# Wide score products of causal attention issued in pieces of at most 256 columns

**Profiler page.** The page is one execution under the profiler, slowest core; times in us unless marked ns, Lnnn a source line. Parts: engine busy times, 40 slices in busy tenths (PEclk is TensorE's granted clock), DMA queues, the critical chain, the costliest instruction groups (busy, mean ns, idle before and its releaser), DMA issues.

```text
span 435.3 us, 6446 instructions
## 1 busy us (share of the span) xinstructions
PE 392.8 (90%) x2394; PEld 242.5 (56%) x2394; DVE 287.2 (66%) x770; ACT 219.2 (50%) x289; POOL 161.0 (37%) x274
## 2 busy tenths in 40 slices
PE   9959999998999899979969899999869677999992
PEld 7846666665655566545445366566324355667462
DVE  6665667756777577765667434348139988798575
ACT  7546655654565465545712521263696862324530
POOL 5102223232232322335432002420640987477841
PEclk9979999999999899998988999999999888999997
DMA  2451744275765611200000000000000000000002
GB/s 88 143 137 49 239 141 129 87 243 133 171 152 139 213 54 56 56 1 0 2 2 0 2 1 2 0 2 0 0 1 2 1 0 0 2 0 2 0 26 72
DMA packets 16406, 25.51 MB, mean 59 GB/s; under 512 B 1867, under 2 KB 6219, under 8 KB 16376
## 3 DMA queue, kind: packets, MB, share of 16 engines
q1 hardware_dynamic: 16376, 25.10, 20.6%
HBM read 17.76 MB, written 7.34 MB: 58 GB/s over the span
## 4 chain that ended last, share of the span: by engine, by line
PE 72%; DVE 9%; ACT 8%; POOL 5%; issue 2%; DMA 2%; SPq 1%; POOLq 0%; DVEq 0%; ACTq 0%
PE ps L1380 16%; PE ps L1245 10%; PE ps L1202 10%; PE ps L1388 9%; PE ps L1222 9%; PE ps L1399 3%; PE ps L1213 2%; PE ps L1140 2%; PE ps L1230 2%; DVE negmax L733 2%; PE ps L1254 1%; POOL rstd L406 1%; ACT probs L583 1%; DVE stats L797 1%; PE ps L1468 1%
## 5 line engine op out<-in xcount | busy, mean ns | idle before, releaser
L583 ACT ACTIVATE probs<-ps 128x1024 f32<-128x1024 f32 x80 | 81.8, 1024 | 75.2 <-PE ps L1222 75.0
L1202 PE MATMUL ps<-km,qm 128*128 128x512 f32 (+3 forms) x256 | 71.1, 377 | 4.5 <-DMA km<-qk_stacks 4.4
L386 POOL TENSOR_SCALAR_AFFINE_SELECT probs<-probs 128x256 f32<-128x256 f32 (+1 forms) x80 | 36.3, 453 | 94.3 <-ACT probs L583 94.3
L1222 PE MATMUL ps<-qm,km 128*128 128x512 f32 (+3 forms) x256 | 60.3, 347 | 7.2 <-DVE negmax L733 7.0
L1202 PEld LDWEIGHTS ps<-km,qm 128*128 128x128 f32 x256 | 43.4, 198 | 35.1 <-issue 22.7
L727 DVE TENSOR_REDUCE negmax<-ps 128x2 f32<-128x1024 f32 x32 | 38.9, 1219 | 22.9 <-PE ps L1207 22.8
L1380 PE MATMUL ps<-tiles,rw 128*128 128x512 f32 x96 | 46.0, 620 | 6.2 <-ACT tiles L628 6.2
L1245 PE MATMUL ps<-probs,vx 128*32 128x256 f32 (+3 forms) x512 | 49.3, 457 | 0.6 <-POOL vx L374 0.4
L1222 PEld LDWEIGHTS ps<-qm,km 128*128 128x128 f32 x256 | 38.7, 197 | 9.8 <-DVE negmax L733 7.9
L730 DVE TENSOR_REDUCE negmax<-ps 128x2 f32<-128x768 f32 x32 | 30.6, 955 | 14.4 <-PE ps L1213 13.9
L628 ACT ACTIVATE tiles<-ps 128x512 f32<-128x512 f32 x21 | 12.4, 595 | 49.1 <-PE ps L1254 49.1
(11 more groups left out here) (183 smaller groups left out, 680.0 us busy)
## 6 DMA issues: line engine op xcount, KB each, us to landing
qm<-qk_stacks SPq DMA_DIRECT2D x15, 384.0 KB
qk_stacks<-qk_hi SPq DMA_DIRECT2D x16, 256.0 KB, 5.2
tw_sb<-in_tw SPq DMA_DIRECT2D x8, 512.0 KB, 6.9
km<-qk_stacks SPq DMA_DIRECT2D x60, 48.0 KB
rw<-in_restw SPq DMA_DIRECT2D x4, 664.5 KB, 5.0
qk_stacks<-qk_lo SPq DMA_DIRECT2D x8, 256.0 KB, 5.1
xs<-in_x SPq DMA_DIRECT2D x4, 256.0 KB, 3.4
out<-tiles SPq DMA_DIRECT2D x4, 256.0 KB, 2.3
```

The lines of the kernel that those rows point to most:

```text
L386: pool.affine_select(out=v[:, :, 0:P], in_=v[:, :, 0:P], pattern=[[0, n], [1, P]], compare_op=ALU.is_ge, fill=0.0, base=0, channel_multipl ...
L583: act.activation(probs[:, G % 2, u * UNIT:(u + 1) * UNIT].rearrange("p (a n) -> p a n", a=2), bank(2 * slots["keys", G, u], 2), ACT.Exp, s ...
L1202: pe.matmul(s[:, c:c + w], qm[:, n, 0, i * P:(i + 1) * P], km[:, n * HG + j, 0:w], start=(c % 512 == 0), stop=False)
L1222: last = pe.matmul(s[:, c:c + w], km[:, n * HG + j, i * P:(i + 1) * P], qm[:, n, 1, T - w:T], start=True, stop=True)
```

**Starting point.**

| | before |
|---|---|
| median of three runs | 434.24 us |
| the profiled execution's own time | 437.08 us |
| its span | 435.3 us |
| TensorE matmul busy | 392.8 us (90%), 2394 products |
| TensorE weight load busy | 242.5 us (56%), 2394 loads |
| VectorE / ScalarE / GpSimd busy | 287.2 / 219.2 / 161.0 us |
| query scores, line 1202 | 256 products, 71.1 us busy |
| key scores, line 1222 | 256 products, 60.3 us busy |
| chain of waits: share of TensorE | 72% |
| chain of waits: lines 1202 and 1222 | 10% and 9% |
| mean granted TensorE clock | 0.955 |

**Reference program.**

```python
B, T, C = x.shape                      # 4, 512, 128
c_kv = x @ W_dkv.T
q = (x @ W_dq.T @ W_uq.T).reshape(B, T, nh, hs).transpose(0, 2, 1, 3)   # nh 16, hs 8
q_lat = jnp.einsum('bhtd,hdl->bhtl', q, k_eff)
attn = jnp.einsum('bhtl,bsl->bhts', q_lat, c_kv) / math.sqrt(hs)
attn = jnp.where(causal_mask[None, None], -jnp.inf, attn)
attn = jax.nn.softmax(attn, axis=-1)
ctx = jnp.einsum('bhts,bsl->bhtl', attn, c_kv)
```

**Change tried.** Each score product whose width is over 256 columns is issued as two: 512 as 256 and 256, 384 as 256 and 128. Both pieces use the same weights, and each loads them itself. The mask products, the packing into units, the waits and the signals stay as they are. The start flag of a query product is set for the piece that begins a bank.

```diff
+            def halves(w):
+                return [(at, min(w - at, T // 2)) for at in range(0, w, T // 2)]
+
...
                         i = NT - 1 - rank
-                        pe.matmul(s[:, c:c + w], qm[:, n, 0, i * P:(i + 1) * P], km[:, n * HG + j, 0:w],
-                                  start=(c % 512 == 0), stop=False)
+                        for at, wide in halves(w):
+                            pe.matmul(s[:, c + at:c + at + wide], qm[:, n, 0, i * P:(i + 1) * P],
+                                      km[:, n * HG + j, at:at + wide], start=((c + at) % 512 == 0), stop=False)
...
                 for j, i, c, w in segments(u):
-                    last = pe.matmul(s[:, c:c + w], km[:, n * HG + j, i * P:(i + 1) * P],
-                                     qm[:, n, 1, T - w:T], start=True, stop=True)
+                    for at, wide in halves(w):
+                        last = pe.matmul(s[:, c + at:c + at + wide], km[:, n * HG + j, i * P:(i + 1) * P],
+                                         qm[:, n, 1, T - w + at:T - w + at + wide], start=True, stop=True)
                 last.then_inc(S["e_psum"], 1)
```

**After the run.** Slower: a run takes 1.9% more time than it did.

The changed kernel takes 443.93 us (median of four runs, 440.33 to 446.98) against 434.41 us before (median of four runs by now): 9.5 us slower by the medians. The ratio is 1.019 with a 95% interval of 1.0118 to 1.0262; it leaves out one disturbed run of the changed kernel. Run again later, beside a control, the changed kernel took 444.14 us against 434.32 us, ratio 1.0238 (1.016 to 1.0315).

The account below looks back on a forecast made before the run. The prediction took TensorE to bound the attention: 1.9 us for 512-wide splits plus 7.0 for 384-wide ones make 8.9 us, about 1 us perhaps swallowed by waits, giving 442.0 us, 8 times in 10 between 437.0 and 447.0.

Parts of the forecast that it names:

- TensorE sets the pace in the attention: In the attention TensorE is busy 39.93 of 40 us at full granted clock, VectorE 28.95, ScalarE 24.09.
- The 384-wide splits, 0.055 us each, 7.0 us: Score products of 384 as 256 and 128: a 384 and 128 pair takes 0.055 us more, times 128 splits, 7.0 us.
- The 512-wide splits, 0.015 us each, 1.9 us: Score products of 512 as two pieces go from 0.23 to about 0.245 us, loads under streams; 128 splits add 1.9 us.
- About 1 us swallowed by waits: In the attention, the few waits for an exponential, maximum or mask may absorb about 1 us of the added time.
- The way to the faster side, pieces letting the next load in earlier: Score products: each split gives back 0.02 us, 256 splits end near 429 us; chance of faster 0.06.

**Why the prediction was right, and what it mis-sized.**

It forecast 442.0 us, between 437.0 and 447.0, and slower. Measured were 443.93 us, with 434.41 before.

**The main cause of the loss is that a product with a full fp32r weight load of 128 columns behind it took 0.105 to 0.12 us here even where it streamed only 128 or 192 columns, and splitting a 384-wide product leaves a second piece whose stream is too short to cover the load behind it.** By the estimate below this is 6.9 of the 9.5 us. With only the 384-wide products split, half of the change, the kernel took 443.98 us, the whole loss. A key unit of 384, 128, 384, 128 columns went from 0.52 to 0.63 us for the same columns. When the weights of the two original 128-column products in such a unit were cut from 128 to 32 columns, with their streams and the splits kept, it was back at 0.52 us and the kernel at 436.21 us, 3.5 us of the gain in these units; the same cut with nothing split changed nothing (434.45 against 434.32 us). The Trainium skill, page "TensorE: Matmul & The Clock Gate", section "LDWEIGHTS (loading the stationary operand)", gives a load its number of columns over 1.2 in ns, which makes an estimate of 107 ns for 128 columns; six products in 0.63 to 0.65 us agree. The same page's section "Back-to-back issue gap" says that the spacing of products is set by load and stream together, which these units show.

**TensorE sets the pace in the attention:** right. A group of four heads with no work of the next batch in it went from 10.42 to 10.90 us while VectorE's and ScalarE's busy times stayed at 287.2 and 219.2 us.

**The 384-wide splits, 0.055 us each, 7.0 us:** right in kind and nearly in size. Split alone they lengthen such a group, which has eight of them, from 10.42 to 10.88 us, by 0.46, 0.057 each. The size is partly luck: it was a middle taken between 0.02 and 0.10 for each split, without a reason for the middle, and that middle is 0.06, or 7.7 us, not 0.055. Three products at the 0.105 us of such a unit make 0.315 for the pair that was 0.26, which is the 0.055. Split in 192 and 192 these products took 445.0 us, so what counts is that no piece costs less than the load behind it, not the width of 128.

**The 512-wide splits, 0.015 us each, 1.9 us:** too much. Split alone they gave 435.29 us against 434.59, ratio 1.0005 (0.9963 to 1.0048), and 0.02 us a group, 0.3 us in all. The loads behind 256-wide pieces added next to nothing to their streams. The term came from the gap between load starts (0.12 us for each 256-wide piece), which was set against half of a chain piece (0.23 us) although the two views cut time at different points; the pieces of the chain alone, 0.46 to 0.52 us for two whole products before and 0.47 to 0.53 for the four pieces after, give nearly nothing.

**About 1 us swallowed by waits:** about right. Eight groups away from the long stalls grew from 88.62 to 92.06 us together, 0.43 each and not 0.48, because those at a batch's border, which have waits of their own, grew by only 0.3 to 0.4. Sixteen times 0.43 is 6.9 us, an estimate of what the loads cost in all, 1 us under the 7.9 forecast.

**What the sum had no term for is the granted clock.** The forecast took it as full, by a stretch in which it was 1.00. In both traces of the changed kernel it falls to 1.2 GHz for some 3 us after each of three stalls of 1.96 to 2.60 us in which TensorE waits for a maximum, and a fall costs up to 1.6 us (26.40 against 24.82 us for two groups with the same work in the kernel before, with and without one). The trace of the kernel before had two such falls, and two other traces without the 384-wide splits had none. One or two falls more than before would be worth 1.6 to 3.2 us and fit the 2.6 us between the loads' 6.9 us and the measured 9.5; between the first two traces it was one. That share stays an estimate, since only one or two executions of each kernel were traced. The traces, eight of seven kernels, show that the falls go with the 384-wide splits (behind twelve of twelve stalls with them and full weights; behind three of twelve without them or with the weights cut to 32 columns); how the splits bring them about isn't shown. The idle time before a fall was 1.96 us in the changed kernel, 1.70 with only the 384-wide products split and 1.84 in the kernel before, which also had 1.85 without one. The two errors, 1 us too much for the loads and nothing for the clock, partly cancel.

**The way to the faster side, pieces letting the next load in earlier:** not there. Four pieces of 256 columns took 0.47 us or more, two whole 512-wide products 0.46 or more, and no kernel with splits was faster than the one before.

**What to carry to other kernels.**

Before splitting a product, set each piece's stream against the load of the product behind it, and look at what stands next in order: 512 as 256 and 256 was nearly free here, 384 as 256 and 128 cost 0.057 us each time, because the 128-column piece is too short for the full load behind it, and 192 and 192 cost as much. The units here fit a sum over their products of the longer of each stream and the load behind it, so a short product is best placed ahead of one whose load is short too, as the cut to 32 weight columns suggests. Where TensorE is full and also stalls for about 2 us at fixed places, look at the granted clock behind each stall, in both traces, before putting the whole difference down to instructions.

**What the runs showed of the hardware.**

- Among key products with a full load behind, the time didn't grow with the columns up to 256: fp32r pieces of 128, 192 and 256 columns all took 0.105 to 0.12 us. With the two 128-column products of a unit of six given loads of 32 columns, the unit went from 0.63 to 0.52 us.
- The clock fell after stalls of TensorE of only 1.70 to 2.74 us, and it didn't after others of 1.84 to 2.72 us. Ahead of the first stall of the changed kernel TensorE had been busy without a gap for 10 us (2.00 of each 2 us from 88 to 98 us). In the changed kernel the three stalls with the groups around them took the same time within 0.02 us in two profiled executions, although the clock ahead of the attention had differed (0.83 and 1.00 of full speed in the first 20 us), which speaks for the program's order of work and against chance, as far as two executions can.
- Cutting the weights of 64 of 640 score products from 128 to 32 columns gained 7.8 us, of which only 3.5 are seen in the units; in the trace two of the three falls of the clock were gone as well.
